# A gated delta rule and a mixture of experts on one core: the sums of the queries' products, by VectorE or by TensorE

### Which function is being tuned?

```python
def step(S, inp):                      # scanned over 1024 tokens, for each of 8 x 16 = 128 heads
    qt, kt, vt, at, bt = inp
    v_hat = jnp.einsum('bij,bi->bj', S, kt)
    err = vt - v_hat
    S = at[:, None, None] * S + bt[:, None, None] * (kt[:, :, None] * err[:, None, :])
    o = jnp.einsum('bij,bi->bj', S, qt)
    return (S, o)
...
x = L0_attn_x                          # [8, 1024, 256]
xn = _layernorm(x, axis=-1)
s = _L0_attn_ref(xn, ...)              # projections, causal convolution, the scan above, RMS norm, gate, @ Wo
g = _silu(_L0_ffn_ref(xn, ...))        # top 2 of 8 experts, 256 -> 512 -> 256, layer norm
x = x + s * g
```

### What does the change do?

`q_sum` is gone. `q_prod` writes its products in another order (i, j, c, with the summed index outermost) into a ring in SBUF with room for eight chunks, two groups of four. TensorE adds up one group with 16 float32 matmuls of 256 columns against the identity, each with one i, accumulated in PSUM (`queries`); VectorE copies the 256 sums out of PSUM two groups later (`q_take`). The groups' places in TensorE's instruction order are fixed in tables: after which unit, half, or token tile. Groups 1 to 16 stand among the projections, up to 23 ahead of the experts, 24 to 47 among the halves, up to 58 ahead of the output projection, and 59 to 64 in it. A PSUM bank for the sums is taken from the transposes, which now have one instead of two; so the rows of an expert tile are turned in two steps with `expert_out` between them, and ScalarE's copy `columns` of a token tile goes ahead of the unit's evacuation. The routing moves from chunk 21 of block 1 to the end of block 1. Buffers are laid over each other in other places, and the stores and loads of the scan's blocks (`store_o`, `load_heads`) stand at other points of the queue. The core of the diff:

```diff
-MID = 21
+QG = 4
+NQ = NCH // QG
 POOL_TAPS = 3
+
+
+Q_UNITS = {48: 1, 53: 2, 61: 3, 65: 4, 69: 5, 75: 6, 82: 7, 86: 8, 117: 9, 123: 10, 127: 11, 130: 12, 139: 13, 143: 14, 147: 15,
+     151: 16}
+Q_SCATTER = 23
+Q_HALVES = {1: 24, 13: 25, 15: 26, 17: 27, 19: 28, 21: 29, 23: 30, 25: 31, 27: 32, 39: 33, 41: 34, 43: 35, 45: 36, 47: 37, 49: 38,
+     51: 39, 53: 40, 65: 41, 67: 42, 69: 43, 71: 44, 73: 45, 75: 46, 77: 47}
+Q_NORM = 58
+Q_LAST = {4: 59, 9: 60, 14: 61, 18: 62, 23: 63, 28: 64}
...
-        qg = sb("qg", [P, NCH, CH, DH])
-        work = sb("work", [P, 2 * DH * TB + 3 * CH * DH * DH])
+        qg = sb("qg", [P, NCH, DH, CH])
+        work = sb("work", [P, 2 * DH * TB + CH * DH * DH])
         kg = work[:, 0:DH * TB].rearrange("p (n i c) -> p n i c", n=NCH, i=DH)
         uj = work[:, DH * TB:2 * DH * TB].rearrange("p (n j c) -> p n j c", n=NCH, j=DH)
         tmp = work[:, 2 * DH * TB:]
         CSQ = CH * DH * DH
         prod_w = tmp[:, 0:CSQ]
-        prod_q = tmp[:, CSQ:2 * CSQ]
-        outer = tmp[:, 2 * CSQ:3 * CSQ]
+        outer = prod_w
...
+        prod_q = sb("prod_q", [P, 2, QG * CH * DH * DH])
-        x_ps = ps("x_ps", [P, 2, 2, HT], F16)
+        x_ps = ps("x_ps", [P, 2, HT], F16)
+        q_ps = ps("q_ps", [P, HT])
...
+            nq = [0]
+
+            def queries(upto):
+
+                while nq[0] < upto:
+                    q = nq[0]
+                    src = prod_q[:, q % 2, :].rearrange("p (k i x) -> p k i x", k=QG, i=DH)
+                    pe.wait_ge(s["pq_full"], QG * (q + 1))
+                    if q > 0:
+                        pe.wait_ge(s["q_free"], q)
+                    for i in range(DH):
+                        last = nc.tensor.matmul(q_ps[:, 0:QG * DH * CH].rearrange("p (k x) -> p k x", k=QG), ident[:, :], src[:, :, i, :], start=i == 0, stop=i == DH - 1)
+                    last.then_inc(s["q_full"], 1)
+                    nq[0] = q + 1
...
                 for w in range(UNITS):
                     unit(tau, w)
+                    queries(Q_UNITS.get(tau * UNITS + w, 0))
                     if tau + 1 < NB and 2 <= w < 2 + B:
                         transposes((tau + 1) * B + w - 2)
+            queries(2 * NQ)
...
+            queries(Q_SCATTER)
+            for j in range(KC):
+                rows_in(0, j)
             hidden(0)
             for u in range(2 * TILES):
                 turn(u)
                 if u + 1 < 2 * TILES:
                     hidden(u + 1)
+                if u % 2 == 0 and u // 2 + 1 < TILES:
+                    rows_in(u // 2 + 1, 0)
                 expert_out(u)
+                queries(Q_HALVES.get(u, 0))
                 if u % 2 == 0 and u // 2 + 1 < TILES:
-                    rows_in(u // 2 + 1)
+                    rows_in(u // 2 + 1, 1)
...
             pe.wait_ge(s["y_ev"], 4 * TILES)
             pe.wait_ge(s["tables_done"], 1)
+            queries(Q_NORM)
...
                 last.then_inc(s["s_full"], 1)
+                queries(Q_LAST.get(n, 0))
...
+                    if tau + 1 < NB and 3 <= w < B + 3:
+                        columns((tau + 1) * B + w - 3)
                     unit(tau, w)
                     if tau + 1 < NB:
                         nb = (tau + 1) * B
...
                             stats(nb + w)
                         if 1 <= w < B + 1:
                             norm(nb + w - 1)
-                        if 3 <= w < B + 3:
-                            columns(nb + w - 3)
...
-                chain_done(max(at_d[h], at_q[0]))
+                chain_done(at_d[h])
+                dve.wait_ge(s["pq_full"], at_q[0])
                 at_s[h] = step(V.scalar_tensor_tensor(out=st[h], in0=st[h], scalar=gq[:, n, CH - 1:CH], in1=dl[h],
                                                       op0=ALU.mult, op1=ALU.add))
 
-            def q_prod(n):
-                chain_done(max(at_s[0], at_s[1], at_q[1]))
-                at_q[0] = step(V.tensor_tensor(pq, bc_mid(state, CH),
-                                               qg[:, n, :, :].rearrange("p (o c) i -> p o c i", o=1).broadcast_to([P, DH, CH, DH]), ALU.mult))
-
-            def q_sum(n):
-                chain_done(max(at_q[0], at_o[0], at_o[1]))
-                at_q[1] = step(V.tensor_reduce(oj[:, n, :, :], pq, AX, ALU.add))
+            def q_prod(tau, n):
+                c = tau * NCH + n
+                g, k = c // QG, c % QG
+                chain_done(max(at_s[0], at_s[1]))
+                dst = prod_q[:, g % 2, k * CSQ:(k + 1) * CSQ].rearrange("p (i j c) -> p i j c", i=DH, j=DH)
+                V.tensor_tensor(dst, last_of(state.rearrange("p j i -> p i j"), CH),
+                                qg[:, n, :, :].rearrange("p i (o c) -> p i o c", o=1).broadcast_to([P, DH, DH, CH]),
+                                ALU.mult).then_inc(s["pq_full"], 1)
+                at_q[0] = c + 1
+
+            def q_take(tau, m):
+
+                dve.wait_ge(s["q_full"], tau * NQ + m + 1)
+                V.tensor_copy(oj[:, m * QG:(m + 1) * QG, :, :].rearrange("p n j c -> p (n j c)"),
+                              q_ps[:, 0:QG * DH * CH]).then_inc(s["q_free"], 1)
 
             def second_half(n, part):
 
                 if part == 0:
                     ku_prod(n, 1)
                 elif part == 1:
-                    q_sum(n)
                     ku_sum(n, 1)
                 else:
                     next_state(n, 1)
 
             def chunk(tau, n):
+                if n % QG == 0 and n >= 2 * QG:
+                    chain_done(at_o[1])
+                    q_take(tau, n // QG - 2)
...
-                q_prod(n)
+                q_prod(tau, n)
...
+                q_take(tau, NQ - 2)
                 chain_done(cn[0])
+                acc = wu_flat[:, 0:DH * TB].rearrange("p (n j c) -> p n j c", n=NCH, j=DH)
                 at = 0
                 for gap in range(CH):
                     w_ = CH - gap
-                    part = tmp[:, 0:NCH * DH * w_].rearrange("p (n j c) -> p n j c", n=NCH, j=DH)
-                    pre_done(pre(V.tensor_tensor(part, uj[:, :, :, 0:w_], bc_mid(m_ts[:, :, at:at + w_], DH), ALU.mult)))
-                    pre_done(pre(V.tensor_tensor(oj[:, :, :, gap:CH], oj[:, :, :, gap:CH], part, ALU.add)))
+                    part = wu_flat[:, DH * TB:DH * TB + NCH * DH * w_].rearrange("p (n j c) -> p n j c", n=NCH, j=DH)
+                    pre_done(pre(V.tensor_tensor(part if gap else acc, uj[:, :, :, 0:w_], bc_mid(m_ts[:, :, at:at + w_], DH), ALU.mult)))
+                    if gap:
+                        pre_done(pre(V.tensor_tensor(acc[:, :, :, gap:CH], acc[:, :, :, gap:CH], part, ALU.add)))
                     at += w_
-                sq = tmp[:, 0:DH * TB].rearrange("p (n j c) -> p n j c", n=NCH, j=DH)
+                q_take(tau, NQ - 1)
+                dve.wait_ge(s["q_free"], (tau + 1) * NQ)
+                pre_done(pre(V.tensor_tensor(oj, oj, acc, ALU.add)))
+                sq = wu_flat[:, DH * TB:2 * DH * TB].rearrange("p (n j c) -> p n j c", n=NCH, j=DH)
                 pre_done(pre(V.tensor_tensor(sq, oj, oj, ALU.mult)))
...
-                    if tau == 1 and n == MID:
-                        dve.wait_ge(s["lg_free"], NB)
-                        dve.wait_ge(s["tables_done"], 1)
-                        for hf in range(4):
-                            gating(hf)
-                        dispatch()
                 finish(tau)
+                if tau == 1:
+                    dve.wait_ge(s["lg_free"], NB)
+                    dve.wait_ge(s["tables_done"], 1)
+                    for hf in range(4):
+                        gating(hf)
+                    dispatch()
```

More of the change, by code:

```diff
@@ L115, in bass_delta_moe @@
         w_mean = sb("w_mean", [P, E * KC])
-        x_in = sb("x_in", [P, RING, D])
-        xn_row = sb("xn_row", [P, RING, D])
+        row_flat = sb("row_flat", [P, RING * 2 * XW])
+        x_in = row_flat[:, 0:RING * D].rearrange("p (r d) -> p r d", r=RING)
+        xn_row = row_flat[:, RING * D:2 * RING * D].rearrange("p (r d) -> p r d", r=RING)
+        rowpair = row_flat[:, :].rearrange("p (r a w) -> p r a w", r=RING, a=2)
         xhl = sb("xhl", [P, RING, 2 * D], F16)
-        junk = sb("junk", [P, 2, HID], F16)
+        junk = sb("junk", [P, D], F16)
+        junk_e = xhl[:, 0:2, :]
         stat = sb("stat", [P, RING, 6])
-        rowpair = sb("rowpair", [P, RING, 2, XW])
+        zeros = sb("zeros", [P, XW])
         xT_flat = sb("xT", [P, 2 * 2 * KC * B * (HALO + TB)], F16)
@@ L260, in bass_delta_moe @@
         wqkv_raw = kq_flat[:, TAPS * 3 * D:(TAPS + KC) * 3 * D].rearrange("p (k c) -> p k c", k=KC)
[L261 to L266, removed]
+        wtap = q_flat[:, 0:3 * D]
+        wgd_raw = q_flat[:, 3 * D:3 * D + KC * P].rearrange("p (k c) -> p k c", k=KC)
+        wab_raw = q_flat[:, 3 * D + KC * P:3 * D + KC * P + KC * 2 * H].rearrange("p (k c) -> p k c", k=KC)
+        brow32 = q_flat[0:E, 1100:1100 + HID + D]
```

(54 more changed lines are left out.)

52 lines of the change are left out of this document (23 added, 29 removed).

### What does the profiler show before the change?

How to read it: one execution, slowest core, us unless ns; L and a number is a source line. 1 busy time by engine, 2 the same in 40 slices (tenths; PEclk the granted TensorE clock), 3 DMA queues, 4 the chain that set the end, 5 groups by cost and what they waited for, 6 DMA issues and landing times.

```text
span 3053.5 us, 26638 instructions
## 1 busy us (share of the span) xinstructions
PE 1426.0 (47%) x7334; PEld 784.3 (26%) x7334; DVE 2915.4 (95%) x4511; ACT 1028.6 (34%) x2541; POOL 1118.9 (37%) x1262
## 2 busy tenths in 40 slices
PE   3979999990000399799988990000003220010001
PEld 1434444440000255455555550000002210000000
DVE  7199999999999999999999999999999999999995
ACT  4445555520000266466655664234430000000000
POOL 5141112200588411511133118998878640020002
PEclk9999999995555699899999995555555565555555
DMA  7459433230344443234332334334543560020001
GB/s 185 159 172 284 139 100 97 92 119 25 95 139 129 147 151 107 92 101 168 111 101 94 112 133 91 58 69 97 124 95 102 164 198 0 12 70 0 0 0 55
DMA packets 305597, 319.68 MB, mean 105 GB/s; under 512 B 33908, under 2 KB 282520, under 8 KB 301224
## 3 DMA queue, kind: packets, MB, share of 16 engines
q1 hardware_dynamic: 280872, 284.35, 30.0%
q0 software_dynamic: 24576, 33.64, 5.4%
HBM read 179.26 MB, written 138.63 MB: 104 GB/s over the span
## 4 chain that ended last, share of the span: by engine, by line
DVE 95%; PE 2%; DMA 1%; issue 1%; POOL 0%; SPq 0%; ACT 0%; POOLq 0%; DVEq 0%
DVE work L1363 11%; DVE work L1349 10%; DVE d_ps L1354 10%; DVE delta L1368 10%; DVE work L1377 10%; DVE work L1382 9%; DVE d_ps L1372 5%; DVE wu L1317 2%; DVE work L1313 2%; DVE work L1358 2%; DVE work L1421 2%; DVE work L1420 2%; DVE work L1288 2%; DVE work L1225 1%; DVE wu L1248 1%; DVE wu L1254 1%
## 5 line engine op out<-in xcount | busy, mean ns | idle before, releaser
L692 PE MATMUL y_ps<-wo_sb,og 128*128 128x256 f32 x128 | 46.9, 503 | 1123.9 <-POOL og L1077 1118.3
L1363 DVE TENSOR_TENSOR work<-work 128x512 f32<-128x512 f32 x512 | 366.5, 716 | 0.6
L1349 DVE TENSOR_TENSOR work<-d_ps,wu 128x512 f32<-128x512 f32 x512 | 351.4, 686 | 0.3
L1354 DVE TENSOR_REDUCE d_ps<-work 128x32 f32<-128x512 f32 x512 | 351.2, 686 | 0.3
L1368 DVE TENSOR_REDUCE delta<-work 128x128 f32<-128x512 f32 x512 | 346.0, 676 | 0.0
L692 PEld LDWEIGHTS y_ps<-wo_sb,og 128*128 128x128 f32 x128 | 31.5, 258 | 1134.8 <-POOL og L1077 657.0
L1377 DVE TENSOR_TENSOR work<-d_ps,qg 128x1024 f32<-128x1024 f32 x256 | 311.8, 1218 | 0.0
L669 PE MATMUL y_ps<-wp,passing 128*128 128x256 f32 x1248 | 311.0, 392 | 0.6 <-ACT passing L830 0.6
L1382 DVE TENSOR_REDUCE work<-work 128x64 f32<-128x1024 f32 x256 | 309.5, 1209 | 0.3
L1026 POOL TENSOR_SCALAR svar<-ssq 128x1 f32<-128x1 f32 x156 | 79.4, 509 | 588.8 <-ACT junk L813 587.6
L1077 POOL TENSOR_TENSOR og<-og,wp 128x1024 f32<-128x1024 f32 x16 | 48.5, 3048 | 586.4 <-DMA wp<-o_scratch 586.4
(11 more groups left out here) (233 smaller groups left out, 3636.8 us busy)
## 6 DMA issues: line engine op xcount, KB each, us to landing
qkv_scratch<-passing SPq DMA_DIRECT2D x96, 256.0 KB, 2.5
kqv<-qkv_scratch SPq DMA_DIRECT2D x24, 1024.0 KB, 9.2
xs_scratch<-rowpair SPq DMA_DIRECT2D x39, 514.0 KB, 4.6
xT<-xs_scratch SPq DMA_DIRECT2D x39, 514.0 KB, 5.0
wp<-w_scratch SPq DMA_DIRECT2D x39, 512.0 KB
wp<-in_w SPq DMA_DIRECT2D x39, 512.0 KB
ys_scratch<-y_sb SPq DMA_DIRECT2D x78, 256.0 KB, 2.6
x_in<-in_x SPq DMA_DIRECT2D x128, 128.0 KB, 2.5
```

The lines of the kernel that those rows point to most:

```text
L1349: at_w[h] = step(V.tensor_tensor(pw[h], bc_mid(st[h], CH), wu[:, n, :, 0:DH].rearrange("p (o c) i -> p o c i", o=1).broadcast_to(CJI), ALU ...
L1354: at_v[h] = step(V.tensor_reduce(vh[h], pw[h], AX, ALU.add))
L1363: at_o[h] = step(V.tensor_tensor(po[h], kg[:, n, :, :].rearrange("p (o i) c -> p o i c", o=1).broadcast_to(JIC), bc_mid(uj[:, n, h * HJ:(h ...
```

### How long did it take before?

| | us |
|---|---|
| median of three executions | 3057.57 (3057.01 to 3065.64) |
| the profiled execution | 3055.24 |
| its span in the trace | 3053.5 |
| VectorE busy | 2915.4 (95%) |
| TensorE matmul busy | 1426.0 (47%) |
| GpSimd busy | 1118.9 (37%) |
| ScalarE busy | 1028.6 (34%) |

### What was predicted before the run?

VectorE was taken to bound the kernel; its 283 us net gain alone would give 2775 us. Instead the output projection was to set the end: group 64 at about 2685 plus 185 us, near 2875 us, range 2800 to 2950.

### Faster or slower?

Faster: a run takes 3.1% less time than it did.

The changed kernel takes 2961.64 us (median of four executions, 2958.35 to 2974.77) where the kernel before takes 3059.09 us: a ratio of 0.9686 with an interval of 0.9652 to 0.972, so about 97 us less.

The account below looks back on a forecast made before the run.

Parts of the forecast that it names:

- to save 283 us: VectorE in the scan: 309.5 us of query reductions go, 27 us of copies out of PSUM come, net about 283 us.
- the place of the last group: Output projection: it follows VectorE until group 64, at about 2685 us, with 36 tiles left behind it.
- charged with 150 us more: Expert stage: TensorE, read as 95% busy, gets 24 groups of sums there, adding about 150 us.
- The slower way: TensorE behind its tables, VectorE losing 5 us in each of 64 groups: end near 3100 us; slower had chance 0.03.
- 16 times 379 ns: TensorE's sums: a group of 16 float32 matmuls at 379 ns each takes 6 us at full clock.
- the forecast's start and end: Expert stage: starts later, after block 1's routing and group 23's sums, multiplied at about 1090 us; ends near 2030 us.
- The norm stage: Gather and norm after the experts: some 460 us as before, putting the first output projection near 2490 us.
- the projection behind the scan sets the end: Kernel's end: it moves from VectorE's scan, which would give 2775 us, to the output projection, near 2875 us.
- 4.5 blocks of 40 us: Output projection behind group 64: 36 tiles, at about 40 us per block of eight, take 185 us.

### Why was the prediction right in its direction and too far in size?

The forecast was 2875 us in a range of 2800 to 2950, faster with a chance of 0.95. It is faster, by 97 us and not by 184, and the time lies 12 us above the range.

**The main cause: VectorE, which was to save 283 us, gave back 126.5 us waiting for TensorE's sums.** The reductions and copies came out as priced, 282.6 us less, and VectorE's whole busy time fell by 299.8 us. The step that failed is the place of the last group: the forecast had VectorE finish its products at about 2685 us, and they were finished at 2821.7 us. TensorE was seen to be 95% busy in the expert stage and was charged with 150 us more, but the scan's own progress was not tied to it. The products go through a ring of eight chunks, two groups, so VectorE can be no more than two groups ahead, and when the engine that had no room falls behind, the engine that was to be relieved stands still. When ScalarE emptied the PSUM bank of the turned rows earlier, with nothing else changed, VectorE's waits fell by 67.6 us, its last result came 67.5 us earlier, and the span was 67.4 us shorter, the median 51 us. When each group had 1 matmul instead of 16, the waits fell by 100 us and the median time by 100 us. So the time follows these waits nearly one to one.

Of the 137 us, 27 are the forecast's own arithmetic: the last product ended at 2994.7 us before, and 283 us less is 2712, not 2685. The other 110 are the 126.5 us of waits less the 17 us by which VectorE saved more than forecast.

**The slower way was named but not weighed.** The forecast's case for the other side was just this, at 5 us lost in each of 64 groups. The total was 126.5 us, 2.0 us a group, but not in each group: 23 of VectorE's 64 copies of the sums waited, 20 of them in the expert stage for 88.7 us and 3 among the projections for 37.8 us, and eight of the 23 hold 115.1 us. These eight are the first and last groups of a block. The last group's sums are needed at once when a block is finished, and among the experts TensorE reached the place of each block's first group late: the products of group 33 were ready at 1617.9 us and its sums were begun at 1652.0. Within a block VectorE waited at most 2.2 us for any group. A loss that can take any size from zero up belongs into the sum, not into a tail of it.

**The second cause of TensorE's lateness was not in the sum at all: one PSUM bank for the turned rows in place of two.** The sums' bank was taken from them. So the rows of an expert tile are turned in two steps, which was noted as part of the change and priced at nothing. It showed as 93 us of TensorE waiting for ScalarE's copy in the expert stage, 47 us net of waits that went away; taking most of it back by the order on ScalarE brought 51 us of time. That the wait comes of the one bank is read from the timeline and from that run; no run had the second bank back.

**The matmuls were priced nearly right, partly by luck.** The forecast took 16 times 379 ns, 6 us a group. But the trace has two records of 379 ns for each float32 matmul, and they overlap; a group took 7.07 us at the full granted clock, and 10.1 us for group 23, where the mean granted clock was 0.7. The 24 groups in the expert stage took 166 us in the records that the trace has, 172 us with the missing ones (150 forecast). The 95% that it read for TensorE in the expert stage was one stretch of 100 us; over the whole stage TensorE was 91% busy before. The stage came to 1004 us, where the forecast's start and end make 930; of the missing 74 us, 47 are the longer waits, 16 the sums, 9 the other matmuls, and 2 I can't place.

**The experts began 49 us later than forecast** (1149 us, where the forecast's 1100 is worked back from its end). Their first rows stood behind group 23, as the forecast said, but its products were ready at 1121 us and not at 1090, for VectorE had by then waited 37.8 us for sums among the projections. Then its sums took 10.1 us, and the first output came 15.5 us behind the first rows. With that group put behind the first half instead, the experts began 29.3 us earlier and the median was 17 us less, little more than the spread of the executions.

**The norm stage was longer than carried over, and it cost little if anything.** It was taken as 460 us and took 514, so that the output projection began at 2667.5 us and not at 2490. But TensorE, once there, waited 13.4 us for VectorE before the very first group of sums (59, whose products were ready at 2683.3 us), and 54.9 us before the six groups together, so it was VectorE's lateness that set the last group and not the projection's late start. The stage's growth has two parts. With the reduction left out of the old kernel and nothing put in its place, the stage went from 465 to 496 us: GpSimd's gathers beside the scan's chunks went from 1609 to 1822 ns, and 42 of the 128 gathers in place of 23 fell between two blocks, where VectorE prepares and finishes them and a gather took 2.3 to 2.5 us. In the changed kernel 48 fell there. The Trainium skill, page "SBUF — State Buffer", section "Who interferes with whom", has the rule for it: a VectorE instruction with two inputs in SBUF contends with a GpSimd instruction that reads SBUF, and a reduction never contends. The traces agree in direction: VectorE's products with all inputs in SBUF fill 41% of the stage before, 44% with the reduction left out and 52% in the changed kernel, and the gathers' mean over the stage goes from 1768 to 2016 and 1971 ns. Their size does not follow this share, since the middle kernel has the slowest gathers.

**That the projection behind the scan sets the end was right, and its pace was underrated.** The 35 tiles behind the last group (the forecast counted 36) took 2973.0 - 2834.9 = 138 us, with 190 left for them between 2685 and 2875 (its 4.5 blocks of 40 us are 180). A block of eight took about 30 us with VectorE idle, where the 40 us of the forecast had been read beside a busy VectorE. GpSimd's additions there take 723 ns with VectorE idle and 874 beside it, which is a part of it. This error hid some 50 us of the others: the last products came 137 us late, their sums 13 us behind them, and the tail was 52 us shorter, which makes the 98 us between 2875 us and the span. Still, 123.0 us now lie behind the start of VectorE's last result where 32.1 did, and that is the other place where the gain went. With the last six groups placed one to five tiles later, it fell to 96.9 us, and the median was 25 us less, of which 10 or so may be the spread between executions.

The whole is: 299.8 us less work, 126.5 us waiting, 90.9 us more behind the last result, 80.5 us shorter in the profiled executions.

### What carries over to other kernels?

When work is moved off the busiest engine, look at the stage and not the average: TensorE was 47% busy over the span and 91% in the stage where 24 of the 64 groups had to go. The stages ahead count too: among the projections, where TensorE was 96 to 100% busy from 200 to 600 us before the change, 16 groups cost VectorE 37.8 us of waiting. A short ring between two engines makes each wait for the other, so the engine that receives the work must be costed with all that the move takes from it, such as a PSUM bank that had let it run ahead. And if groups of work have fixed places in another engine's order, every place is a wait for one side or a delay for the other; the last one decides how much is left when the long engine is done. Look at the ends of the blocks first, where the short engine's result is needed at once.

### What did the runs show of the hardware that was not expected?

GpSimd's speed depends on what VectorE does beside it. In the norm stage before the change a gather took 2493 ns between two blocks of the scan, where VectorE works long products of operands in SBUF, and 1609 ns beside the chunks, where over two fifths of its time goes to reductions; with the longest of them left out it took 1822 ns beside them. The same additions and multiplications of 128x256 in the output projection, in the changed kernel (count, busy us, mean ns, idle before), while VectorE is working and after it has ended:

```profile
L1120 POOL TENSOR_TENSOR row_flat<-row_flat,xT 128x256 f32<-128x256 f32 x23 | 21.1, 918 | 54.9 <-ACT xT L939 54.8
L1124 POOL TENSOR_TENSOR xhl<-row_flat 128x256 f32<-128x256 f32 x23 | 20.1, 874 | 1.8
```

```profile
L1120 POOL TENSOR_TENSOR row_flat<-row_flat,xT 128x256 f32<-128x256 f32 x32 | 23.2, 724 | 2.5 <-ACT xT L939 2.5
L1124 POOL TENSOR_TENSOR xhl<-row_flat 128x256 f32<-128x256 f32 x32 | 23.1, 723 | 2.5
```

918 and 874 ns with VectorE beside them, 724 and 723 ns without it.

Summing by an identity in float32 is not cheap: 16 matmuls of 256 columns took 7.07 us of TensorE at the full granted clock, and 8.6 to 10.2 us at the mean granted clocks of 0.7 to 0.83 in the stretches where it did little else, for what four reductions of 1209 ns did in 4.8 us on VectorE. The 379 ns of a record don't give this time, as there are two records for a float32 matmul and they overlap. The move pays by whose time it is and not by speed.
